# Attention softmax: sums and product with the reciprocal moved to ScalarE's activations

### What is the reference?

```python
def _L0_gnn_ref(X, adj, mask, Wqk, Wv):
    qk = X @ Wqk
    q, k = jnp.split(qk, 2, axis=-1)
    v = X @ Wv
    agg = jnp.einsum('bij,bjd->bid', adj, k * mask[:, :, None])
    w = inv_scale * mask * jnp.einsum('bid,bid->bi', q, agg)
    return jax.nn.softmax(w, axis=1)[:, :, None] * v

x = x + _L0_gnn_ref(_layernorm(x), adj, nodemask, Wqk, Wv)
x = x + _L0_ffn_ref(...)      # routed, 8 experts, 2 of them per token
x = x + _L1_gnn_ref(...)      # three graph layers
x = x + _L1_ffn_ref(...)      # one of 16 experts per graph
```

### What was edited?

The subtraction of the maximum on VectorE becomes a negation of the eight maxima, which ScalarE takes as bias of the exponential, read straight from the scores' bank; there is one activation for each of the two graphs of a row, and each also gives its sum. VectorE keeps the reciprocal. ScalarE multiplies by it in two activations, which stand in its queue behind `copy_zv(GT * g + 2)`. The waits are adapted.

```diff
             def exp_w(g):
                 act.wait_ge(w_sub_done, g + 1)
-                act.activation(w_exp[:, :, :], w_sub[:, :, :], ACT.Exp).then_inc(w_exp_done, 1)
+                wait(act, w_rcp_done, g)
+                for b in range(2):
+                    act.activation(w_exp[:, b], bank[7][0:GT, b * NODES:(b + 1) * NODES], ACT.Exp, bias=w_neg[:, b:b + 1],
+                                   accum_out=w_sum[:, b:b + 1]).then_inc(w_exp_done, 1)
+
+            def prob(g):
+                act.wait_ge(w_rcp_done, g + 1)
+                wait(act, p_mm, g)
+                for b in range(2):
+                    act.activation(w_prob[:, b], w_exp[:, b], ACT.Copy, scale=w_rcp[:, b:b + 1]).then_inc(w_prob_done, 1)
...
                 if g >= 1:
                     exp_w(g - 1)
                 copy_zv(GT * g + 2)
+                if g >= 1:
+                    prob(g - 1)
                 if g + 1 < GROUPS:
                     copy_xnT(2 * g + 2)
                     norm_x(g + 1, 1)
...
             exp_w(GROUPS - 1)
+            prob(GROUPS - 1)
...
             def p_to_columns(g):
-                pe.wait_ge(w_prob_done, g + 1)
+                pe.wait_ge(w_prob_done, 2 * (g + 1))
...
-                    pe.wait_ge(w_sub_done, ROUTE_AT[part] + 2)
+                    pe.wait_ge(w_exp_done, 2 * (ROUTE_AT[part] + 2))
...
                 dve.wait_ge(w_max_done, g + 1)
-                dve.tensor_tensor(w_sub[:, :, :], rows, w_max[:, :].unsqueeze(2).to_broadcast([GT, 2, NODES]),
-                                  ALU.subtract).then_inc(w_sub_done, 1)
-
-            def prob(g):
-                dve.wait_ge(w_exp_done, g + 1)
-                dve.tensor_reduce(w_sum[:, :], w_exp[:, :, :], AX.X, ALU.add).then_inc(w_sum_done, 1)
-                dve.wait_ge(w_sum_done, g + 1)
+                dve.tensor_scalar(w_neg[:, :], w_max[:, :], -1.0, None, ALU.mult).then_inc(w_sub_done, 1)
+
+            def one_over_sum(g):
+                dve.wait_ge(w_exp_done, 2 * (g + 1))
                 dve.reciprocal(w_rcp[:, :], w_sum[:, :]).then_inc(w_rcp_done, 1)
-                dve.wait_ge(w_rcp_done, g + 1)
-                dve.tensor_tensor(w_prob[:, :, :], w_exp[:, :, :],
-                                  w_rcp[:, :].unsqueeze(2).to_broadcast([GT, 2, NODES]), ALU.mult
-                                  ).then_inc(w_prob_done, 1)
...
                 dot_w(GT * g)
                 if g >= 1:
-                    prob(g - 1)
+                    one_over_sum(g - 1)
```

More of the change, by code:

```diff
@@ L235, in program @@
         w_max = sb("w_max", [GT, 2])
-        w_sub = sb("w_sub", [GT, 2, NODES])
+        w_neg = sb("w_neg", [GT, 2])
         w_exp = sb("w_exp", [GT, 2, NODES])
@@ L338, in program @@
         w_exp_done = sem("w_exp_done")
-        w_sum_done = sem("w_sum_done")
         w_rcp_done = sem("w_rcp_done")
@@ L1718, in _ @@
             stats_x1(GROUPS - 2)
-            prob(GROUPS - 1)
+            one_over_sum(GROUPS - 1)
             add_x1(GROUPS - 1)
```

### Where does the old version spend its time?

The page is one execution under the profiler, slowest core; times in us unless marked ns, Lnnn a source line. Parts: engine busy times, 40 slices in busy tenths (PEclk is TensorE's granted clock), DMA queues, the critical chain, the costliest instruction groups (busy, mean ns, idle before and its releaser), DMA issues.

```text
span 1364.9 us, 28473 instructions
## 1 busy us (share of the span) xinstructions
PE 1225.4 (90%) x7190; PEld 1033.3 (76%) x7191; DVE 798.8 (59%) x2154; ACT 534.3 (39%) x1148; POOL 566.9 (42%) x712
## 2 busy tenths in 40 slices
PE   7988885987899969999999999995999998999974
PEld 6766664876788858888888888884877777777762
DVE  2898868667634433444444444443577786778762
ACT  4666654432223312333333333331455444454531
POOL 3556785464466475123203302005445454453310
PEclk9999987998999989999999999998999999999996
DMA  9667664455566567334324423113258776677745
GB/s 296 197 195 239 207 212 158 142 168 165 150 200 218 174 193 214 94 106 146 101 99 149 130 77 93 54 54 97 87 163 206 211 221 192 190 216 204 202 125 168
DMA packets 172361, 222.37 MB, mean 163 GB/s; under 512 B 34176, under 2 KB 131200, under 8 KB 172288
## 3 DMA queue, kind: packets, MB, share of 16 engines
q1 hardware_dynamic: 133632, 129.29, 31.6%
q0 software_dynamic: 38656, 92.30, 22.3%
HBM read 159.00 MB, written 62.52 MB: 162 GB/s over the span
## 4 chain that ended last, share of the span: by engine, by line
PE 49%; DVE 6%; issue 3%; POOL 1%; DMA 1%; ACT 1%; SPq 1%; DVEq 0%; POOLq 0%
PE bank L1129 26%; PE bank L1220 9%; PE bank L1206 5%; PE bank L1258 4%; PE bank L1153 3%; DVE work L1781 2%; PE bank L1121 1%; PE bank L1232 1%; POOL work L757 1%; DVE st L1796 1%; DVE work L1788 1%; ACT xg L950 1%; DVE w_lo L1856 1%; DVE w_lo L1862 1%; DMA work<-xs_dram 0%
## 5 line engine op out<-in xcount | busy, mean ns | idle before, releaser
L886 ACT ACTIVATE hsT_hi<-bank 128x512 fp32r<-128x512 f32 x135 | 80.8, 598 | 378.5 <-PE bank L1153 378.5
L1697 DVE TENSOR_TENSOR work<-bank,work 128x512 f32<-128x512 f32 x135 | 93.3, 691 | 174.6 <-PE bank L1129 87.0
L1220 PE MATMUL bank<-gw_sb,work 128*128 128x256 f32 x768 | 185.1, 388 | 0.0
L1129 PE MATMUL bank<-w_hi,xsT_hi 128*128 x540 | 182.1, 419 | 0.0
L1129 PE MATMUL bank<-w_lo,xsT_hi 128*128 x540 | 170.4, 397 | 0.0
L1129 PE MATMUL bank<-w_hi,xsT_lo 128*128 x540 | 168.0, 393 | 0.0
L1220 PEld LDWEIGHTS bank<-gw_sb,work 128*128 128x128 f32 x768 | 140.6, 191 | 17.3 <-ACT work L945 0.2
L669 POOL DMA_DIRECT2D w_hi<-in_w x48 | 35.7, 760 | 273.5 <-PE bank L1129 273.4
L757 POOL DMA_INDIRECT work<-ys_dram,slot_now x128 | 126.6, 989 | 49.4 <-issue 36.0
L645 POOL DMA_INDIRECT xs_dram<-xg,slot_now x128 | 126.8, 990 | 38.5 <-issue 33.1
L1690 DVE TENSOR_TENSOR hsT_lo<-bank,hsT_hi 128x512 fp32r<-128x512 f32 x135 | 93.4, 692 | 75.0 <-ACT hsT_hi L886 73.9
(11 more groups left out here) (187 smaller groups left out, 2288.6 us busy)
## 6 DMA issues: line engine op xcount, KB each, us to landing
work<-in_we SPq DMA_DIRECT2D x128, 256.0 KB, 2.9
work<-in_w POOLq DMA_DIRECT2D x48, 512.0 KB, 4.4
w_hi<-in_w POOLq DMA_DIRECT2D x48, 512.0 KB, 5.4
work<-xs_dram SPq DMA_DIRECT2D x135, 128.0 KB, 2.1
ys_dram<-work SPq DMA_DIRECT2D x135, 128.0 KB
work<-in_x SPq DMA_DIRECT2D x16, 512.0 KB, 6.6
x_dram<-work SPq DMA_DIRECT2D x16, 512.0 KB, 3.1
n_dram<-work SPq DMA_DIRECT2D x16, 512.0 KB, 4.0
```

Of the source, the lines that this page charges most:

```text
L886: act.activation(hsT_hi[:, i.slot], bank[0][:, :], ACT.Copy).then_inc(hsT_hi_ready, 1)
L1129: mm = pe.matmul(to, a[:, k * P:(k + 1) * P], w[:, ds(w_columns + k * n, n)], start=(a is hi and w is w_hi and k == 0), stop=(a is lo and ...
L1220: mm = pe.matmul(bank[2 + pair][:, j * D:(j + 1) * D], hT[:, 2 * pair + j, k], gw_sb[:, layer, k], start=(k == 0), stop=(k == KD - 1))
L1697: dve.tensor_tensor(h_sb[:, i.slot], bank[4 + i.slot][:, :], g_sb[:, i.slot], ALU.mult).then_inc(h_done, 1)
```

### What were the times without the change?

| | |
|---|---|
| median of 3 runs | 1368.28 us |
| the profiled execution: its time, its span | 1366.67 us, 1364.9 us |
| TensorE matmul busy | 1225.4 us, 90% |
| VectorE busy | 798.8 us, 59% |
| ScalarE busy | 534.3 us, 39% |
| GpSimd busy | 566.9 us, 42% |
| mean granted clock of TensorE | 0.959 |

### What was predicted before the run?

The prediction saw no saturated engine in the first stage, only a loop of hand-overs where a late w_prob holds TensorE; 10 us of added waits, taken at 0.6, cost 6 us, giving 1374.5 us, range 1364 to 1384.

### Faster or slower?

The edit hardly moved the run time (-0.38%).

The changed kernel takes 1361.56 us (median of 10 runs, 1358.97 to 1366.3) against 1366.9 us of the kernel before in the same runs (10 runs, 1365.2 to 1370.04). The ratio is 0.9962, with a 95% interval of 0.9949 to 0.9974: faster by about 5.2 us, where 1374.5 us was forecast. The forecast had the kernel 6 us slower. The profiled execution has a span of 1357.8 us, 7.1 us less than before. Behind the first stage nothing moved: from the last turn of probabilities (`p_to_columns(15)`) to the end there are 1357.8 - 224.5 = 1133.3 us after and 1364.9 - 231.7 = 1133.2 us before.

A forecast was written before the change was run, and what follows sets the result against it.

The forecast's parts named there:

- `w_prob` comes 0.9 us later in all of TensorE's waits for it: First stage: products behind the next tile's copies on ScalarE give TensorE w_prob 0.9 us later, 10 us over 11 waits.
- TensorE's wait for `w_prob` would show the change: First stage: TensorE, taking its queue in order, idled 13.9 us in 11 waits for w_prob; the change shows there.
- The costs on ScalarE: Per first-stage group: exponentials with sums about 0.8 us, two products about 0.2 us each; about 1 us more on ScalarE.
- 10 us of waits pass on with 0.6: First stage: VectorE's 0.7 us gain in routing groups and GpSimd's scatters hide some delay, so 6 us of 10 remain.
- The way to the other side: First stage: VectorE's order sets most of the pace; 7 us off, perhaps 3 lost, 1364 us; over 0.3% faster: chance 0.10.

### Why was the prediction wrong?

**The main cause of the gain is the work taken off VectorE's queue in the first stage, 0.68 us per group (798.8 to 787.9 us busy), while ScalarE had room for what it was given.** The forecast was 6 us slower; the changed kernel is 0.38% faster (ratio 0.9962, 0.9949 to 0.9974), about 5.2 us. With a sum and a product of the removed shapes put back on VectorE, unread by anyone, it took 1365.8 us, 0.9991 (0.9977 to 1.0005) of the time before: most of the gain is gone, and what is left is within the noise. With ScalarE's new load alone on the old kernel the time was 0.9995 of it.

**That `w_prob` comes 0.9 us later in all of TensorE's waits for it, and that nothing else in the loop moves: the step that failed.** The prediction added up one cost, 0.9 us in 11 waits for the probabilities, of which it let 0.6 pass on. In the group it was read from, the delay is 0.73 us, but there VectorE stood idle, waiting for the exponential. In eight of the 16 groups VectorE was the late one: before the change its reciprocal came 1.8 to 4.5 us behind the start of the exponential, against 0.6 to 1.0 us in the others. These eight hold 14.5 of the 18.8 us for which TensorE's weight load waited for `w_prob`. In them the probabilities are now ready between 0.7 us earlier and 0.2 us later than before, counted from the exponential; in the longest case, group 4, TensorE takes them 4.49 in place of 4.99 us behind it. In three further groups `w_prob` comes 1.6 us later, but before, TensorE had come for it only 1.4 us after it was ready. Over the 16 groups the time from the exponential to the turn of the probabilities went from 44.1 to 43.0 us, of which group 9, where TensorE was at half clock before, makes up 1.6 us. The prediction had said that VectorE was late in groups with routing work, but had allowed for it only in its factor of 0.6, and had taken the price from one group of the other kind.

**That TensorE's wait for `w_prob` would show the change: wrong place.** Its 13.9 us became 13.6 us. What moved is the other wait, for the columns of scores that VectorE's dot products deliver: 15.3 to 12.1 us. The sum had no term for it: VectorE's relief was counted only as far as it makes `w_prob` earlier. Yet VectorE's dot products stand in the same queue behind the softmax's operations.

**The costs on ScalarE: about right, with errors that cancel in part.** It forecast 1 us per group more; busy time rose by 11.9 us, 0.74 per group. The exponential pair with its sums takes about 0.7 us (0.8 forecast), but the next copy already starts 0.58 us behind the pair's start, so the copies are pushed out by 0.37 us and not by 0.6; the two products take 0.57 us together, not 0.4.

**That 10 us of waits pass on with 0.6: too much of it.** With the products done twice, TensorE waited 8.2 us more for `w_prob` and the time rose by 1.5 to 2.7 us, depending on which of two sets of runs of the changed kernel it is compared with: a fifth to a third. Its wait for `w_col` fell by 4.0 us at the same time, so a part of the delay runs out there. The product moved to ScalarE alone, which delays `w_prob` without taking the sum off VectorE, gave 1.0009 (0.9995 to 1.0024): no loss of 6 us either, but no gain.

**The way to the other side, 1364 us: in the main, this is what happened, with a chance of 0.10 for anything faster by over 0.3%.** It said that VectorE's order sets the loop's pace and gives back 7 us against 3 lost. Measured: 5.2 us net. The rows on which it could have been weighed were in the trace before: TensorE's wait for `w_col` (15.3 us) is as large as that for `w_prob` (13.9 us), and between 60 and 160 us VectorE is busy for 87.25 us, as long as TensorE with 87.22 us.

**What the prediction did not have: the clock, a smaller part.** In the profiled execution before, TensorE ran at 1.2 in place of 2.4 GHz for two stretches of 3.4 us between 60 and 160 us, behind idle times of its weight load of 3.45 and 3.07 us. With the change, in both of its profiled executions, the idle times there are 2.96 and 2.02 us and the clock is full. At half speed 6.8 us do the work of 3.4; with the 3 us less of half clock in the rest of the stage that is at most 4.9 of the 7.1 us between the profiled spans. The clock is not needed for the gain, though. Eight groups (1, 2, 3, 5, 6, 7, 8 and 10) went at full clock in both kernels, and they took 98.3 us before and 95.1 us with the change (96.0 in its second profiled execution), and again 98.4 us with the load put back on VectorE. Over all executions, too, the mean granted clock hardly differs: 0.960 in 20 of the changed kernel, 0.959 in 54 of the kernel before, and 0.960 in the ten with the load put back, which took 1365.8 us. The 0.001 between the first two is 1.4 of 1365 us, so an estimate of the clock's share is 1 to 2 us, with an uncertainty as large. Nor does the clock follow from these waits alone: with ScalarE's new load alone on the old kernel the same two idle times were 3.45 and 3.07 us, as before, and 13.7 us of that window went at half clock in place of 6.8. No run changed the clock alone.

**The parts.** Sums on ScalarE with the product left on VectorE: 0.9982 (0.9968 to 0.9997), about half. The product alone: nothing. Both: 0.9962 and, in a second set of runs, 0.9971 (0.9953 to 0.9988). That the two together give more than the sum of the parts fits the traces, since only together do they shorten VectorE's queue without making TensorE wait longer for `w_prob`; the intervals are too wide to call that shown.

### What carries over to other kernels?

Where engines go round a loop of hand-overs, list all the waits of the engine that sets the end, not only the one at the changed tile. Work that leaves a busy in-order queue shortens the waits of everything behind it, here the dot products. Price a delay in several groups of different kinds, above all in those where the engine that gives the work away was the late one, and count a longer wait only as far as the next wait does not take it up.

### What did the runs show of the hardware?

On operations this small, half the elements save little on ScalarE: the exponential on 4x128 from SBUF took 298 ns, and one on 4x64 from SBUF took 242 ns in the run with ScalarE's load alone:

```profile
L844 ACT ACTIVATE w_exp<-w_sub 4x64 f32<-4x64 f32 x32 | 7.7, 242 | 2.9 <-DVE w_sub L1357 2.9
```

Read from the scores' bank with a bias from a tile, as in the changed kernel, the one on 4x64 took 291 ns, and a product on 4x64 with a scale from a tile took 335 ns. The read-out of each sum takes 185 ns more. In the timeline they overlap: two products take 0.57 us, and the pair of exponentials with read-outs about 0.7 us.

The Trainium skill's page "VectorE: DVE Perf Modes" says, in its section on the TRN2 errata, that operations of VectorE and ScalarE with a source in SBUF pay a fixed cost for each instruction; from its line for ScalarE, 224 cycles plus one per element at 1.2 GHz, an estimate for 64 elements is 240 ns. The trace agrees for the exponential from SBUF, 242 ns, but not for the product, 335 ns. Which part of that the scale from a tile costs was not separated.

TensorE's granted clock went with small changes of its waits, but not with them alone (the idle times are those of the weight load). In group 4 an idle time of 2.96 us stood ahead of full clock in the changed kernel, but of 3.4 us at half clock in the run with the load back on VectorE; 3.45 us stood ahead of 3.4 us at half clock in the kernel before and beside 6.8 us in the run with ScalarE's load alone, and 3.74 us beside the 7 us window with a mean of 0.53. The run with the load put back had 2.30 us of idle in the turn before, the changed kernel 0.60; the kernel before and the run with ScalarE's load alone had 1.80 and 1.78 there, and still differ.
